# A dense step-by-patch pixel buffer for the patch products of a ViT tower, filled by VectorE and ScalarE

## The chip, the cores and the metric

One NeuronCore of one Trainium2 chip runs the whole kernel. The metric is the device time of one execution in microseconds (us), over three runs of the kernel before. All data are float32.

## What is computed

64 images of 3 x 224 x 224 pixels become tokens, pass a slice attention block and an encoder layer with a mixture of 8 experts, and leave as 64 x 65 x 128 numbers. The change touches the first step, the patch embedding; the rest matters through the engines that it shares.

```python
patches = X.reshape(B, C, 8, 28, 8, 28)
patches = patches.transpose(0, 2, 4, 1, 3, 5).reshape(B, 64, 3*28*28)
tokens = jnp.einsum('bpi,hi->bph', patches, W) + b
tokens = jnp.concatenate([cls, tokens], axis=1) * pos_embed
h = tokens
h = h + slice_attention(layernorm(h))      # 8 heads, 32 slices
y = layernorm(h)                           # 8-head self-attention, then
h = h + ffn_with_experts(y)                # top-1 of 8 experts, D=128, hidden 512
```

## The kernel before

**Groups and iterations.** The images are worked on in G = 16 groups of 4 (`GI`). A group's pixels are 28 rows of a patch on the partitions, three colours at partitions 0, 32 and 64, and in the free dimension 4 images x 8 patch rows x 224 columns. So one partition holds 256 patches of 28 columns each. Two such buffers, `xbuf[0]` and `xbuf[1]` (both are parts of the tile `arena`), take turns.

**Patch products.** The product over the 28 columns is done in 21 steps (`STEPS`), with all three colours on the partitions at once. The last 7 columns of each colour (`TAIL`) are copied by ScalarE to partitions 96 to 123 of the same buffer, in `pixel_tail` (L1173; the copy itself is the helper at L1181), so that step s holds column s of three colours and one tail column. The matmul at L896 reads its moving operand as `v[:, :, s]`: 256 patches, each 28 elements (112 bytes) from the next. Its result is in `ps_t`.

**The software pipeline.** Iteration i (`body`) runs the patch products of group i, stages A1, A2 and A3 of slice attention for groups i-1, i-2 and i-3, and stages F1 to F4 of the encoder layer for groups i-4 to i-7, 23 iterations in all (`LAST`). Each of the five engines has its own program with the same iterations, cut into 8 slots. In slot s PE issues one `scores` product (L907), a share of the patch products (`T_SLOT` = 2, 2, 2, 3, 3, 3, 3, 3 steps), four transposes (L916), the work of other stages, and four `contexts` products (L927). VectorE (DVE) in its slot takes the maximum of the scores (L1411), subtracts it (L1414), does its share of the other stages, and ends with the context's reciprocal and product (L1519, L1524, tile `cx`). PE's transposes of the next slot wait for that `cx`; PE's next `scores` wait for the subtraction. GpSimd (POOL) makes the masked keys `km` (L806), three small powers (L798), and three sums and products for the residual (L825, L836, L842). Each engine runs its own list strictly in order. From iteration 7 to 15 all stages are at work; from iteration 16 on there are no patch products. Iterations 0 to 7 are written out, 8 to 13 are a loop (`Fori`, L394), the rest is written out again. After that comes the expert stage (`*_tail`).

**Loads.** SyncE's queue (SP) loads the pixels of group i+2 in iteration i (`load_pixels`, L460), after the patch products of group i are done (semaphore `s_tok`). ScalarE copies the tail of group i in slots 1 and 3, and of group i+1 in slot 6.

**Other tiles.** `x_all` keeps the rows of the f1 norm for all 64 images; DVE writes it at L1393, ScalarE and GpSimd read it (L1217, L825). At the start it also holds weights.

## Time and profile before

| what | us |
|---|---|
| median of 3 runs (1095.68 to 1098.26) | 1097.05 |
| span of the profiled execution, first to last instruction | 1094.9 |
| what lies around the span: median less span | 2.1 |
| PE matmul busy | 997.4 (91%) |
| DVE busy | 616.1 (56%) |
| ACT busy | 482.8 (44%) |
| POOL busy | 391.5 (36%) |
| patch products (L896), 672 matmul records | 347.6 |

Of the profiled execution the span is on record, and of the runs the device times; the span stands 2.1 us under their median and 0.8 us under the fastest. A float32 matmul shows as two records, so 16 groups x 21 steps are 672. A record's duration runs to the modelled end of the result, and neighbours overlap: how fast a row of equal matmuls goes is seen from their total length, not from the mean.

### The profile page before, as it was taken

How to read it: one execution, taken by the hardware profiler on the slowest of the kernel's cores; microseconds unless marked ns; L12 is line 12 of the kernel's file. 1: busy time of each engine (PE TensorE's matmuls, PEld its weight loads, DVE VectorE, ACT ScalarE, POOL GpSimd, SP SyncE). 2: the span in 40 equal slices, each digit the busy share in tenths (PEclk: the TensorE clock that was granted, in tenths of full speed). 3: DMA queues.
4: the chain of work that ended last, by engine and by line, in shares of the span. 5: the costliest groups of instructions: out<-in, count | busy, mean ns of one | idle time of the engine just before them, and what ended most of it. 6: DMA issues, size and time to landing. Idle time of an engine off the chain costs nothing.

```text
span 1094.9 us, 20492 instructions
## 1 busy us (share of the span) xinstructions
PE 997.4 (91%) x6474; PEld 749.4 (68%) x6475; DVE 616.1 (56%) x2238; ACT 482.8 (44%) x1011; POOL 391.5 (36%) x495
## 2 busy tenths in 40 slices
PE   2999999999999999999999999999999988659881
PEld 2646666777777776767676767776887767558771
DVE  7134253564757475756565656657555565446662
ACT  1224444545445444454444544453434232138770
POOL 6010011122324233332323242424233244539995
PEclk8888999999999999999999999999758576569996
DMA  7852340421404040404041322000000050024334
GB/s 173 190 115 57 89 94 8 86 66 29 94 1 100 1 99 4 96 5 93 5 93 30 68 53 45 10 0 10 2 10 11 1 184 6 6 54 53 52 49 97
DMA packets 75734, 61.28 MB, mean 56 GB/s; under 512 B 8120, under 2 KB 72348, under 8 KB 75484
## 3 DMA queue, kind: packets, MB, share of 16 engines
q1 hardware_dynamic: 64684, 54.58, 21.1%
q0 software_dynamic: 7808, 4.83, 3.4%
q10 hardware_dynamic: 3184, 1.14, 0.6%
q8 instruction: 31, 0.51, 0.2%
q14 instruction: 27, 0.22, 0.1%
HBM read 51.45 MB, written 11.75 MB: 58 GB/s over the span
## 4 chain that ended last, share of the span: by engine, by line
PE 67%; issue 13%; POOL 11%; DVE 4%; DMA 2%; SPq 1%; ACT 1%; POOLq 0%; DVEq 0%
PE ps_t L896 26%; PE ps_a L940 5%; PE ps_e L927 5%; PE ps_s L907 5%; POOL rs_m L529 3%; PE ps_a L957 3%; PE ps_e L916 2%; PE ps_a L1054 2%; PE ps_a L1036 2%; PE ps_a L1094 2%; PE ps_a L971 2%; PE ps_f L964 2%; POOL rows_by_expert L853 2%; POOL km L806 2%; PE ps_a L1010 1%
## 5 line engine op out<-in xcount | busy, mean ns | idle before, releaser
L896 PE MATMUL ps_t<-arena,w_tok 128*128 128x256 f32 x672 | 347.6, 649 | 6.0 <-ACT arena L1181 6.0
L896 PEld LDWEIGHTS ps_t<-arena,w_tok 128*128 128x128 f32 x672 | 127.7, 205 | 89.1 <-issue 81.8
L1181 ACT ACTIVATE eT<-ps_e 65x260 f32<-65x260 f32 x128 | 49.0, 383 | 270.1 <-PE ps_e L916 269.5
L1519 DVE RECIPROCAL rcx<-ps_e 65x4 f32<-65x4 f32 x128 | 22.5, 176 | 177.1 <-PE ps_e L927 176.4
L806 POOL TENSOR_TENSOR km<-kT,head_mask 128x260 f32<-128x260 f32 x128 | 78.5, 622 | 103.8 <-PE ps_s L907 103.7
L798 POOL TENSOR_TENSOR rs_f<-ve_f,mhalf 65x4 f32<-65x4 f32 x32 | 32.7, 1021 | 205.3 <-DVE ve_f L1383 205.3
L916 PEld LDWEIGHTS ps_e<-ident,e 65*65 65x65 f32 x512 | 57.6, 161 | 70.8 <-issue 70.2
L1181 ACT ACTIVATE arena<-arena 28x1792 f32<-28x1792 f32 x48 | 90.9, 1893 | 30.2 <-DMA arena<-in_x 29.1
L927 PEld LDWEIGHTS ps_e<-va,eT 65*65 65x65 f32 x1024 | 82.5, 156 | 16.9 <-ACT eT L1181 8.0
L927 PE MATMUL ps_e<-va,eT 65*65 65x17 f32 x1024 | 88.8, 221 | 5.2 <-ACT eT L1181 4.9
L907 PE MATMUL ps_s<-km,qT 128*65 128x260 f32 x256 | 92.2, 445 | 0.8 <-POOL km L806 0.6
L862 POOL TENSOR_TENSOR w<-w,mx 65x512 f32<-65x512 f32 x32 | 33.4, 1044 | 160.2 <-DVE mx L1556 157.0
L1411 DVE TENSOR_REDUCE mx<-ps_s 65x4 f32<-65x260 f32 x128 | 53.3, 416 | 63.8 <-PE ps_s L907 63.1
L940 PE MATMUL ps_a<-wT,osb 128*128 128x65 f32 x512 | 73.6, 291 | 0.6 <-DVE osb L1541 0.6
L940 PEld LDWEIGHTS ps_a<-wT,osb 128*128 128x128 f32 x512 | 70.6, 210 | 2.3 <-DVE osb L1541 0.8
L916 PE MATMUL ps_e<-ident,e 65*65 65x65 f32 x512 | 59.1, 244 | 12.4 <-DVE cx L1524 11.6
L524 POOL DMA_INDIRECT h_rows<-osb,idx x40 | 65.1, 1628 | 9.7 <-issue 9.5
L853 POOL DMA_INDIRECT rows_by_expert<-ts,pos_i x64 | 60.4, 944 | 18.4 <-issue 18.4
L1212 ACT ACTIVATE e<-e 65x260 f32<-65x260 f32 x128 | 52.8, 413 | 10.1 <-DVE e L1414 8.2
L1414 DVE TENSOR_TENSOR e<-ps_s,mx 65x260 f32<-65x260 f32 x128 | 54.3, 425 | 5.1
L907 PEld LDWEIGHTS ps_s<-km,qT 128*65 128x65 f32 x256 | 34.9, 163 | 31.2 <-issue 30.2
L836 POOL TENSOR_TENSOR xr<-xr,g_bc 65x512 f32<-65x512 f32 x16 | 20.3, 1267 | 98.2 <-DVE xr L1393 98.2
(241 smaller groups left out, 1942.3 us busy)
## 6 DMA issues: line engine op xcount, KB each, us to landing
arena<-in_x SPq DMA_DIRECT2D x192, 196.0 KB
osb<-rows_by_expert SPq DMA_DIRECT2D x40, 66.0 KB, 2.0
h_rows<-h SPq DMA_DIRECT2D x16, 130.0 KB
out<-h_rows SPq DMA_DIRECT2D x1, 2080.0 KB, 8.5
arena<-in_L_ffn_W SPq DMA_DIRECT2D x1, 2048.0 KB, 8.8
arena<-in_L_tok_W SPq DMA_DIRECT2D x1, 1176.0 KB, 5.6
h_rows<-hT_all SPq DMA_DIRECT2D x2, 512.0 KB
rows_by_expert<-ts,pos_i POOLq DMA_INDIRECT x64, 2.2
```

What stands on the lines that cost most here:

```text
L524: pool.indirect_dma_start(h_dram, bass.IndirectOffsetOnAxis(ap=idx[:, d:d + 1], axis=0), zb[:, d, :], None, compute_op=ALU.add).then_inc(s ...
L806: nc.gpsimd.tensor_tensor(km[:, u % 2, :, :], kv, mv, ALU.mult).then_inc(s_km, 1)
L853: pool.indirect_dma_start(xs_dram, bass.IndirectOffsetOnAxis(ap=pos_i[:, 1 - p, b:b + 1], axis=0), ts[:, 1 - p, b, :], None).then_inc(s_sc ...
L896: mm = nc.tensor.matmul(ps_t[:, 0:GI * NPP], w_tok[:, s, :], v[:, :, s], start=(s == 0), stop=(s == STEPS - 1))
L907: nc.tensor.matmul(ps_s[0:S, 0:UW], qT[:, pq, b * S:(b + 1) * S], km[:, u % 2, :, :].rearrange("p h s -> p (h s)"), start=True, stop=True)\
L916: mm = nc.tensor.transpose(ps_e[0:S, h * S:(h + 1) * S], e2[:, u % 2, h * S:(h + 1) * S], ident[0:S, 0:S])
L927: mm = nc.tensor.matmul(ps_e[0:S, c0 + h * VW:c0 + (h + 1) * VW], eT[:, u % 2, h * S:(h + 1) * S], va[:, pq, b, hd * VW:(hd + 1) * VW], st ...
L940: mm = nc.tensor.matmul(ps_a3[:, b * S:(b + 1) * S], osb[:, b * HH + hh, jj * 128:(jj + 1) * 128], wT[:, pw, b * HH + hh, :], start=True, ...
L1181: nc.scalar.activation(dst, src, ACT.Copy).then_inc(s, 1)
L1212: nc.scalar.activation(e2[:, slot % 2, :], e2[:, slot % 2, :], ACT.Exp).then_inc(s_e2, 1)
L1411: v.tensor_reduce(mx2[:, slot % 2, :], sv, AX, ALU.max).then_inc(s_s2m, 1)
L1414: v.tensor_tensor(e2[:, slot % 2, :].rearrange("p (h n) -> p h n", h=UH), sv, mx2[:, slot % 2, :].unsqueeze(2).broadcast_to([S, UH, S]), A ...
```

## The change

It adds a tile `xd` of 128 partitions x 21 steps x 256 patches, in which the 256 patches of a step lie side by side, and the patch product reads `xd[0:KP, s, :]` (KP = 124) instead of every 28th element. DVE fills partitions 0 to 95 in 8 copies per group (`pixel_columns`): in slots 1 to 7 of iteration i parts 0 to 6 of group i+1, and part 7 in slot 0 of the next iteration. ScalarE fills partitions 96 to 123 in three copies per group, now in slots 4 and 6 (group i+1) and slot 0. For group 0 ScalarE does all 11. Each part waits until PE is done with it for the group before (`s_pt`). Pixel buffers come free by the copies (`s_xm`, `s_xq`), no longer by the products. To make room `x_all` becomes a ring of 4 groups, `x_ring`; the start's weights move to `h2`, `oxT` and `x_ring`. The loop is gone: all iterations are written out.

```diff
+    KP = 96 + PS
+    T_AT = [4, 6]
+    T_DONE = [4, 6, 8]
+    XR = 4
-        x_all = sb("x_all", [S, B, D])
+        x_ring = sb("x_ring", [S, XR * GI, D])
+        xd = sb("xd", [T128, STEPS, GI * NPP])
...
-        def bodies(eng, body, end=G, start=0):
-
-            for i in range(start, LOOP0):
-                body(i, i // 2, i % 2)
-            with eng.Fori(LOOP0 // 2, end // 2, 1) as j:
-                for p in range(2):
-                    body(j * 2 + p, j, p)
-            for i in range(end, LAST):
+        def bodies(eng, body, start=0):
+
+            for i in range(start, LAST):
                 body(i, i // 2, i % 2)
...
-            if not isinstance(g, int) or g >= 2:
-                upto(eng, s_tok, 1, g - 2)
+            if g >= 2:
+                eng.wait_ge(s_xm0, 8)
+                upto(eng, s_xm, 8, g - 3)
+                upto(eng, s_xq, C, g - 2)
...
                 for s in range(s0, s0 + n0_) if half == 0 else range(s0 + n0_, s0 + n_):
-                    if s % TAIL == 0:
-                        upto(pe, s_tail, C, g, s // TAIL + 1)
-                    mm = nc.tensor.matmul(ps_t[:, 0:GI * NPP], w_tok[:, s, :], v[:, :, s],
+                    if s == s0:
+                        if g == 0:
+                            pe.wait_ge(s_xm0, slot + 1)
+                        upto(pe, s_xm, 8, g - 1, slot + 1)
+                    if s == s0 or s % TAIL == 0:
+                        upto(pe, s_xq, C, g, s // TAIL + 1)
+                    mm = nc.tensor.matmul(ps_t[:, 0:GI * NPP], w_tok[0:KP, s, :], xd[0:KP, s, :],
                                           start=(s == 0), stop=(s == STEPS - 1))
...
-                copy(px[96:96 + PS, :, c * TAIL:(c + 1) * TAIL], px[32 * c:32 * c + PS, :, STEPS:PS], s_tail)
+                upto(act, s_pt, 8, g - 1, T_DONE[c])
+                px = xbuf[g % 2].rearrange("p (a n) -> p n a", n=PS)
+                copy(xd[96:96 + PS, c * TAIL:(c + 1) * TAIL, :], px[32 * c:32 * c + PS, STEPS:PS, :], s_xq)
...
+                    if slot == 0 and T and i > 0:
+                        pixel_columns(i, 7)
+                    if slot > 0 and on(i, -1):
+                        pixel_columns(i + 1, slot - 1)
+
+            def pixel_columns(g, k):
+
+                if k == 0:
+                    dve.wait_ge(s_x[g % 2], (g // 2 + 1) * 16 * C * GI)
+                s0, n = sum(T_SLOT[:k]), T_SLOT[k]
+                upto(dve, s_pt, 8, g - 1, k + 1)
+                px = xbuf[g % 2].rearrange("p (a n) -> p n a", n=PS)
+                v.tensor_copy(xd[0:96, s0:s0 + n, :], px[0:96, s0:s0 + n, :]).then_inc(s_xm, 1)
```

**Where the copies stand on DVE, in full iterations.** DVE's list from the end of slot 6 to the start of slot 0, in the kernel before:

```order
L1524 TENSOR_TENSOR cx<-ps_e,rcx 65x64
L1554 TENSOR_REDUCE mx<-w 65x16
L1556 RECIPROCAL mx<-mx 65x16
L388 REGISTER_ALU
L1411 TENSOR_REDUCE mx<-ps_s 65x4
L1414 TENSOR_TENSOR e<-ps_s,mx 65x260
L388 REGISTER_ALU
L1422 SCALAR_TENSOR_TENSOR hT<-ps_t,b_tok,posT 128x4x64
L1371 BN_STATS st_f<-h 65x6 x4
```

and the same place in the changed kernel (L1582 is the new copy, L1429 and L1432 are the old L1411 and L1414):

```order
L1544 TENSOR_TENSOR cx<-ps_e,rcx 65x64
L1588 TENSOR_REDUCE mx<-w 65x16
L1590 RECIPROCAL mx<-mx 65x16
L1582 COPY xd<-arena 96x768
L1429 TENSOR_REDUCE mx<-ps_s 65x4
L1432 TENSOR_TENSOR e<-ps_s,mx 65x260
L1440 SCALAR_TENSOR_TENSOR hT<-ps_t,b_tok,posT 128x4x64
```

Each slot now ends with a copy of 512 or 768 elements per partition, ahead of the next slot's maximum of the scores.

**The start on DVE.** From the last constant of the setup to the product `w_log` that PE's iteration 1 waits for, before:

```order
L1364 MEMSET zeros 1x8
L1422 SCALAR_TENSOR_TENSOR hT<-ps_t,b_tok,posT 128x4x64
L1572 TENSOR_TENSOR w_log<-ps_f,hT_all 128x256
L1576 COPY w_stp<-ps_a 128x1024
L1578 COPY km<-ps_a 128x512
```

and in the changed kernel:

```order
L1382 MEMSET zeros 1x8
L1582 COPY xd<-arena 96x512 x3
L1582 COPY xd<-arena 96x768 x3
L1440 SCALAR_TENSOR_TENSOR hT<-ps_t,b_tok,posT 128x4x64
L1582 COPY xd<-arena 96x768
L1606 TENSOR_TENSOR w_log<-ps_f,hT_all 128x256
L1610 COPY w_stp<-ps_a 128x1024
```

Seven of the eight copies of group 1 now stand ahead of `w_log`, six of them ahead of group 0's `hT`; the first waits for group 1's pixels.

## Rows read from the trace of the kernel before

**Rows 1.** The page: busy times, and the granted TensorE clock in 40 slices

```profile
PE 997.4 (91%) x6474; PEld 749.4 (68%) x6475; DVE 616.1 (56%) x2238; ACT 482.8 (44%) x1011; POOL 391.5 (36%) x495
...
PEclk8888999999999999999999999999758576569996
```

**Rows 2.** Windows, iterations 13 (looped) and 15 (written out): us, busy us (xcount)

```profile
core 0: us, PE busy (x) PEld busy (x) DVE busy (x) ACT busy (x) POOL busy (x), PEclk, DMA share, GB/s
598.50:650.10 51.60, 51.60 (x361) 37.70 (x360) 32.42 (x112) 25.01 (x50) 17.59 (x21) 1.00 0.24 52
701.60:753.20 51.60, 51.60 (x361) 37.70 (x360) 32.41 (x112) 23.32 (x49) 17.59 (x21) 1.00 0.02 5
```

**Rows 3.** Patch products: timeline of group 0 on PE; windows of L896 alone

```profile
25.17 19.90 PE L896 MATMUL ps_t<-arena,w_tok 128*128 128x256 f32 x42 [5.99 <-ACT arena L1181]
...
25.20:30.70 5.50, 5.50 (x12) 3.81 (x13) 0.50 0.13 33
30.70:44.90 14.20, 14.20 (x31) 6.11 (x30) 1.00 0.82 171
```

**Rows 4.** Dense moving operands: timeline of PE, and the window around the second

```profile
627.09 1.92 PE L971 MATMUL ps_a<-oxT,woutT 128*128 128x260 f32 x8
62.20 1.89 PE L1030 MATMUL ps_a<-w_log,xnT 128*65 128x256 f32 x4
...
58.00:64.80 6.80, 6.01 (x16) 4.06 (x17) 1.42 (x4) 2.38 (x2) 0.00 (x0) 0.50 0.99 205
```

**Rows 5.** Timeline of DVE: copies that read with a step of 28 elements

```profile
6.44 2.42 DVE L1332 COPY arena<-arena 128x588 f32<-128x588 f32 x1 [1.32 <-DMA arena<-in_L_tok_W]
...
9.04 3.46 DVE L1332 COPY arena<-arena 128x588 f32<-128x588 f32 x1
...
12.69 0.70 DVE L1332 COPY arena<-arena 128x588 f32<-128x588 f32 x1
13.31 0.34 DVE L1333 COPY arena<-arena 128x196 f32<-128x196 f32 x1
```

**Rows 6.** Timeline of POOL beside them; tile x_all in iteration 13 (min/median/max ns)

```profile
6.62 1.80 POOL L766 MEMSET osb<- 128x2048 f32 x1
...
10.17 1.89 POOL L780 MEMSET hT_all<- 128x1056 f32 x2
...
L1393 DVE TENSOR_SCALAR x_all<-h,mv_f,rs_f x4: 333/655/1193, 604.7 to 606.9; 65x128 f32 x4
L825 POOL TENSOR_TENSOR xr<-x_all,bo_bc x1: 1268/1268/1268, 604.5 to 604.5; 65x512 f32<-65x512 f32 x1
```

**Rows 7.** ScalarE: durations of the 48 tail copies (min/median/max ns), and 512 elements

```profile
L1181 ACT ACTIVATE arena<-arena x48: 1694/1987/2002, 23.3 to 729.1; 28x1792 f32<-28x1792 f32 x48
...
65.56 0.63 ACT L1256 ACTIVATE w<-w 65x512 f32<-65x512 f32 x1 [3.63 <-DVE w L1565]
```

**Rows 8.** Windows: PE's slots 5 to 0, 1 to 4; then DVE's

```profile
687.30:708.70 21.40, 21.40 (x147) 14.71 (x146) 15.32 (x46) 9.41 (x20) 9.91 (x12) 1.00 0.05 13
708.70:738.90 30.20, 30.20 (x216) 22.95 (x215) 17.21 (x67) 15.60 (x29) 7.68 (x10) 1.00 0.00 0
688.00:712.10 24.10, 24.10 (x168) 16.90 (x167) 18.52 (x61) 10.10 (x21) 11.24 (x14) 1.00 0.04 12
712.10:739.60 27.50, 27.50 (x195) 20.75 (x193) 14.02 (x53) 14.86 (x27) 6.36 (x8) 1.00 0.00 0
```

**Rows 9.** Window of iteration 16, the first without patch products

```profile
755.40:803.40 48.00, 42.19 (x320) 36.50 (x318) 31.84 (x110) 20.19 (x47) 17.69 (x21) 0.77 0.03 7
```

**Rows 10.** Timeline of the start: SP's pixel loads of groups 1, 2 and later; DVE, ACT

```profile
33.30 7.51 SPq L471 DMA_DIRECT2D arena<-in_x  x12
...
50.68 65.74 SPq L471 DMA_DIRECT2D arena<-in_x  x36
...
47.63 0.42 DVE L1572 TENSOR_TENSOR w_log<-ps_f,hT_all 128x256 f32<-128x256 f32 x1 [1.93 <-PE ps_f L1130]
...
77.09 0.48 DVE L1422 SCALAR_TENSOR_TENSOR hT<-ps_t,b_tok,posT 128x256 f32<-128x256 f32 x1 [6.21 <-PE ps_t L896]
...
48.95 1.69 ACT L1181 ACTIVATE arena<-arena 28x1792 f32<-28x1792 f32 x1 [19.89 <-DMA arena<-in_x]
```

More of the change, by code:

```diff
@@ L199, in vit_tower_kernel @@
         s_gapz = sem("blocks_zeroed")
-        s_tail = sem("pixel_tail_copied")
-        s_tok = sem("patch_products")
+        s_xm = sem("pixel_columns_dense")
+        s_xm0 = sem("first_pixel_columns_dense")
+        s_xq = sem("pixel_tail_dense")
+        s_pt = sem("patch_products_by_slot")
         s_hT = sem("tokens_transposed")
@@ L824, in body @@
                     upto(pool, s_t, 1, f3 - 1)
-                    nc.gpsimd.tensor_tensor(xr[:, :, :], part(x_all, f3, GI), bo_bc[:, :].unsqueeze(1).broadcast_to([S, GI, D]),
+                    nc.gpsimd.tensor_tensor(xr[:, :, :], part(x_ring, f3 % XR, GI), bo_bc[:, :].unsqueeze(1).broadcast_to([S, GI, D]),
                                             ALU.add).then_inc(s_xr, 1)
@@ L1216, in body @@
                             upto(act, s_xaTp, 1, f1 - 1)
-                            copy(xa[:, :, 0:D - 1], part(x_all, f1, GI)[:, :, 0:D - 1], s_xa)
+                            copy(xa[:, :, 0:D - 1], part(x_ring, f1 % XR, GI)[:, :, 0:D - 1], s_xa)
                     if slot == 1 and F1:
@@ L1297, in body @@
                         a.then_inc(s_osb, 1)
-                    if slot == 6 and T and (not isinstance(i, int) or i + 1 < G):
-                        pixel_tail((i + 1) // 2 + 1 if isinstance(i, int) else j + p + 1, 1 - p, 0)
                     if A3 and slot < 4:
@@ L1303, in body @@
                         copy(oxT[:, slot, :], ps_a3[:, 0:R], s_ox)
-                    if slot in (1, 3) and T:
-                        pixel_tail(i // 2 + 1 if isinstance(i, int) else j + 1, p, (slot + 1) // 2)
+                    if slot == 0 and T:
+                        pixel_tail(i, 2)
+                    if slot in T_AT and on(i, -1):
+                        pixel_tail(i + 1, T_AT.index(slot))
             act.wait_ge(s_gapz, 2)
-            bodies(act, body, G - 2)
+            bodies(act, body)
             act_tail(act)
@@ L1429, in body @@
                         if F1:
-                            norm_apply("f1", lambda b: part(x_all, f1 * GI + b, 1).rearrange("p o n -> p (o n)"),
+                            upto(dve, s_xr, 1, f1 - XR)
+                            upto(dve, s_xa, 1, f1 - XR)
+                            norm_apply("f1", lambda b: x_ring[:, (f1 % XR) * GI + b, :],
                                        h2[:, p, :, :], D, s_f1r, s_x2, f1)
```

54 lines of the change are left out of this document (30 added, 24 removed).

## The prediction

> **What bounds the kernel now.** I read the page first, then windows one iteration long. PE is busy for 91% of the span [rows 1], and in a full iteration for 51.60 of 51.60 us at full clock, while DVE has 32.4, ScalarE 25.0 and POOL 17.6 us of work [rows 2]. So from iteration 7 to 15 PE's own list sets the pace, and only what shortens it shortens the kernel. The same two windows show that the looped and the written-out iteration last the same 51.60 us with the same 361 matmul records: writing the loop out is worth nothing.
>
> Next, what a patch product costs PE. Group 0's 42 records take 19.90 us with nothing between them; less the last one's own 0.65 us, (19.90 - 0.65) / 41 = 0.470 us from one to the next. It does not depend on the clock: 12 records in 5.5 us at clock 0.50 (1.2 GHz), 31 in 14.2 us at 1.00 (2.4 GHz) [rows 3]. Products whose moving operand lies densely go (1.92 - 0.38) / 7 = 0.220 us apart for 260 columns, 0.217 for 256, at full clock, and (1.89 - 0.60) / 3 = 0.43 us at half [rows 4]. The difference in the code is the 112-byte step of the moving operand, so the present product is bound by reading it.
>
> **PE's gain.** 42 records per iteration, each 0.470 - 0.217 = 0.25 us sooner: 10.5 us, so that PE's list is 51.6 - 10.5 = 41.1 us, if the clock stays full. At half clock a dense record (0.43) gains only 0.04. The product now uses 124 partitions in place of 128, which changes no column count: nothing.
>
> **DVE's copies.** Eight per group, three of 512 and five of 768 elements per partition. The nearest rows are the setup copies that read with the same step of 28 elements: 588 elements in 0.70 us and 196 in 0.34 us when nothing is in the way, 0.94 ns per element over a base of 0.15 us [rows 5]. So 0.63 and 0.87 us, 3 x 0.63 + 5 x 0.87 = 6.2 us per iteration. The Trainium skill (VectorE: DVE Perf Modes, section on mode 2x_2P) says that a float32 copy inside SBUF moves two elements per cycle of 0.96 GHz. By that rule the eight copies would be 5376 / 2 / 0.96 = 2.8 us and 1.2 us of base, 4.0 us, and my sum would gain a further 13 us over 11 iterations; I hold with the rows, whose reading step is the same.
>
> **How far PE and DVE overlap.** An iteration has two halves [rows 8]. In slots 5, 6, 7 and 0 PE has 21.4 us and DVE, over its own four slots, 18.5; in slots 1 to 4 PE has 30.2 and DVE 14.0. Slots 5 to 0 hold 11 steps (22 records), slots 1 to 4 hold 10 (20 records). So PE: 21.4 - 5.5 = 15.9 and 30.2 - 5.0 = 25.2. DVE: 18.5 + 4 x 0.87 = 22.0 and 14.0 + 3 x 0.63 + 0.87 = 16.8. The two engines can be apart by about a slot only: PE's transposes in a slot wait for the `cx` that DVE writes late in its slot before, and PE's `scores` for DVE's subtraction. So each half goes at the pace of the slower engine: DVE in the first, PE in the second, 22.0 + 25.2 = 47.2 us. That is 4.4 us less than 51.6. If the halves could even out, 41.1 us would remain (10.5 less); that is the other bound.
>
> **Sum.** Iterations 5 to 15, 11 of them with the encoder stages on: 11 x 4.4 = 48 us. Iterations 2 to 4 lack those stages, DVE is lighter there; the bound is 10.5 us each, and since PE's list then no longer covers the chain of slice attention I take 8: 24 us. Iterations 0 and 1 gain nothing, because they wait for pixels: the tail copy of group 1 sat 19.89 us for its DMA, until 48.95 us [rows 10].
>
> **The start pays.** Six copies of group 1 stand ahead of group 0's `hT`, a seventh ahead of `w_log`. They start at 48.95 and take 5.4 us; `hT` and `w_log` add 0.9 us, so `w_log` ends at 55.3 in place of 48.05 (47.63 + 0.42), and iteration 1 starts some 3.5 us later. Then DVE's slot 1 waits for group 2's pixels. Their load is issued at 50.68; group 1's landed 15.65 us after its first issue (33.30 to 48.95), so 66.3 us. Behind that wait stand 6.2 us of copies and 5 us of group 0's softmax work, plus waits for PE: iteration 1 ends at about 80, against 77.1 [rows 10]. Cost 3 us. SP's own order is unchanged, and the loads of later groups are released by copies, an iteration earlier than the products released them: nothing.
>
> **ScalarE.** The three tail copies take 1.7 to 2.0 us each, now with a reading step of 28 throughout. Bounds: 1.7 (as the fastest today) and 3.4 (twice that); I take 1.9. ScalarE's list becomes 25 to 30 us of 47, hidden by DVE and PE; if PE came down to 41 it would still be hidden. Group 0's eight column copies on ScalarE are 3 x 0.63 + 5 x 0.84 = 6.1 us and three tails 5.7 [rows 7]: group 0 is then dense at 23.3 + 11.8 = 35 us, hidden by the wait for group 1 until 48.95.
>
> **The clock.** PE now idles in DVE's half. Where it idled before, in iteration 16, the granted clock was 0.77 [rows 9]. I charge 7 us over the kernel: one stretch at half clock in each iteration, mostly beneath DVE's half. Total: 48 + 24 - 3 - 7 = 62 us off the span of 1094.9, so 1033; the runs' median stands 2.1 us over the span, hence **1035 us**. The ring for `x_all` waits for readers three iterations back: nothing.
>
> **Rivals.**
> *PE alone stays the bound.* If DVE runs ahead in slots 1 to 4 and PE's patch products fill its waits, an iteration is 42 us: 11 x 9.5 + 3 x 9 - 3 = 129, so 968 us. For it: DVE's total, 38.8, is under 41.1. Against: the order within a slot. Chance 0.10.
>
> *The port rival.* Two of the three free-standing setup copies took 2.42 and 3.46 us in place of 0.70, and each ended 0.4 us after a run of POOL memsets; `x_all<-h` took 333 to 1193 ns while POOL's L825 (1268 ns) ran [rows 5, 6]. So a DVE copy inside SBUF stands still while POOL works. At 17.6 us of POOL work per iteration in operations of 0.6 to 1.3 us, each of the 8 copies may lose 0.6 us: 5 us, some 2.8 of it in DVE's half. An iteration is 50.0: 11 x 1.6 + 3 x 6 - 3 - 7 = 26, so 1071 us. Chance 0.20. The Trainium skill (SBUF - State Buffer, section on the two separate sides) has it as a rule that speaks against this change: VectorE in a two-port mode and GpSimd lock one pair of ports, and the one that comes second waits for the other's whole instruction. The trace agrees for VectorE waiting; no row before shows POOL's masks waiting for VectorE.
>
> *The clock, which ends slower.* In iteration 16 PE had 42.19 us of busy time in 48.00 and a mean clock of 0.77, though at full clock its list without patch products is 51.6 - 42 x 0.47 = 31.9 us. If the new gaps bring every iteration to 0.77, PE's list is 41.1 / 0.77 = 53.4 us, 1.8 more than today: 14 x 1.8 + 3 = 28, so 1125 us. It decides once the mean clock is under 41.1 / 51.6 = 0.80. For it: PE idles some 6 of 47 us, as much as in iteration 16. Against: patch products now fill part of those gaps with products twice as dense in time, and what half clock lengthens on PE also closes its gaps. Chance 0.13.
>
> *The step of the moving operand is not the cause.* Then records stay 0.47 apart and the copies only add waits: about 1100. Rows 4 speak against it. Chance 0.04.
>
> **How the numbers follow.** My forecast has 0.53, with 1015 to 1060 as its own range (7.5 us per iteration saved to 2.6). Below it lies the PE-bound case (0.10), above it the port case to 1071 (0.20), then the clock case (0.13). The range 988 to 1104 leaves out the far ends of both. A measurement tells 0.2%, 2.2 us, from no change. Faster: 0.52 of the forecast, 0.10, 0.17 of the port case and 0.01 of the rest, 0.80. Slower: most of the clock case, 0.04 for the step, 0.16 together. Same: 0.04.
>
> **What would show it.** Right: patch records 0.217 us apart where the clock is 1.00; copies of 0.63 and 0.87 us; full iterations near 47 us, with PE idle in slots 5 to 0 behind DVE's `cx` and none in slots 3 and 4; `w_log` at 55 us. Wrong: iterations of 42 us without PE gaps (first rival); copies of 1.2 us and more, or `km` later (port); PEclk under 0.8 in iterations 5 to 15 (clock); records still 0.47 apart.

## The result, and the profile after

The changed kernel has a median of 1089.49 us over 8 runs (1087.78 to 1093.77), the kernel before, on the same chip, 1095.66 over 8 (1092.07 to 1098.26): the ratio is 0.9949, with a 95% interval of 0.993 to 0.9968. It is faster by half a per cent, 6 us, where I had forecast 62. The time lies in the range I gave, in its upper part, but the forecast of the size failed. The profiled execution took 1087.78 us, with a span of 1085.6. The medians here are over all of a kernel's runs, the ratios over those that were not in the slower of the program's two states.

The page, busy time and granted clock, to be read against [rows 1]:

```profile
span 1085.6 us, 19938 instructions
PE 926.6 (85%) x6474; PEld 800.8 (74%) x6475; DVE 730.7 (67%) x2358; ACT 568.1 (52%) x1019; POOL 394.1 (36%) x495
...
PEclk9788869888988989898989898989858665569996
```

PE's busy time fell by 71 us, but the row of nines under PEclk has become a row of 8 and 9: between iterations 5 and 15 the clock now falls once in every iteration. Windows of iteration 13 (before, 51.60 us [rows 2]), cut where the clock changes:

```profile
core 0: us, PE busy (x) PEld busy (x) DVE busy (x) ACT busy (x) POOL busy (x), PEclk, DMA share, GB/s
594.40:602.10 7.70, 6.07 (x53) 5.06 (x52) 7.45 (x25) 3.25 (x8) 3.54 (x4) 1.00 0.01 3
602.10:612.30 10.20, 10.20 (x51) 8.99 (x50) 9.08 (x31) 6.31 (x9) 1.79 (x2) 0.50 0.45 101
612.30:645.60 33.30, 31.23 (x261) 27.16 (x259) 23.28 (x65) 19.98 (x33) 12.48 (x15) 1.00 0.23 51
```

In the first stretch PE is idle for 1.63 of 7.70 us while DVE is full (7.45). Then follow 10.2 us at 1.2 GHz in which PE is busy throughout, then the rest at 2.4. The iteration lasts 51.20 us, 0.4 less than before. Iterations 5 to 15 together, in the kernel before and in the changed one:

```profile
191.20:755.40 564.20, 564.20 (x3873) 410.70 (x3871) 348.97 (x1179) 272.28 (x525) 181.13 (x217) 1.00 0.21 48
187.40:745.70 558.30, 520.88 (x3871) 451.52 (x3870) 425.44 (x1266) 317.80 (x524) 183.95 (x218) 0.89 0.20 45
```

They are 5.9 us shorter. PE has 43 us less of busy time in them, and is idle for 37 us where it never was before.

The copies, in instructions by their forms, to be read against [rows 5] and [rows 7]:

```profile
L1194 ACT ACTIVATE xd<-arena 28x1792 f32<-28x1792 f32 x48 | 167.4, 3488 | 13.1 <-DMA arena<-in_x 12.3
L1582 DVE COPY xd<-arena 96x768 f32<-96x768 f32 x75 | 115.8, 1546 | 3.1 <-PE ps_t L902 3.0
L1582 DVE COPY xd<-arena 96x512 f32<-96x512 f32 x45 | 27.6, 623 | 25.5 <-DMA arena<-in_x 25.1 <-PE ps_t L902 0.5
```

The copy of two steps (512 elements) takes 0.62 us, as forecast; the one of three steps (768) 1.55 and not 0.87; ScalarE's tail 3.49 and not 1.9. And PE's patch products at full clock, in its timeline:

```profile
381.87 1.08 PE L902 MATMUL ps_t<-xd,w_tok 124*128 124x256 f32 x4
383.83 1.46 PE L902 MATMUL ps_t<-xd,w_tok 124*128 124x256 f32 x6
```

At full clock a dense record follows the one before it after about 0.2 us (two more records add 0.38 us here, and 0.43 to the 1.03 us that a row of four takes elsewhere), where it was 0.47 [rows 3]. So PE's part of the bargain came true. Last, what PE waits for in iteration 13 (us in total, times, longest; `e` is the subtracted scores and `cx` the context, both by VectorE, and `eT` is ScalarE's copy of PE's transposed `e`, which the `contexts` products need):

```profile
PE ps_e L922 <- DVE cx L1544: 1.8, 2, 1.4
PE ps_s L913 <- DVE e L1432: 1.1, 1, 1.1
PE ps_e L933 <- ACT eT L1194: 0.4, 1, 0.4
PE ps_a L1067 <- DVE oT L1424: 0.3, 1, 0.3
```

Where the gain went can be read slot by slot. The table gives the lengths of the eight slots of one full iteration, from one `scores` product to the next in PE's timeline, for the two kernels and for experiments that follow below (us). Each trace is one execution, and can lie off its kernel's median: those with zero products, by slot room and with copies in the gaps are the shortest of their runs.

| kernel (iteration) | 0 | 1 | 2 | 3 | 4 | 5 | 6 | 7 | all |
|---|---|---|---|---|---|---|---|---|---|
| before (13) | 4.9 | 6.0 | 5.3 | 9.7 | 9.2 | 6.1 | 4.2 | 6.2 | 51.6 |
| changed (13) | 6.0 | 8.3 | 6.1 | 8.3 | 7.7 | 5.5 | 3.0 | 6.4 | 51.2 |
| changed + zero products (11) | 6.2 | 7.3 | 4.3 | 8.3 | 7.7 | 5.5 | 3.0 | 6.4 | 48.6 |
| no copies (12) | 4.1 | 5.6 | 5.3 | 8.3 | 7.7 | 4.6 | 2.7 | 5.2 | 43.5 |
| copies in light half (11) | 5.6 | 6.6 | 4.3 | 8.5 | 7.7 | 5.5 | 3.0 | 6.3 | 47.5 |
| by slot room (12) | 3.9 | 5.2 | 5.3 | 8.7 | 7.7 | 5.6 | 3.0 | 5.5 | 44.9 |
| the same, three-step copies (12) | 4.1 | 5.6 | 5.3 | 8.7 | 7.7 | 10.6 | 4.5 | 4.7 | 51.2 |
| copies in the gaps (12) | 4.1 | 5.6 | 5.5 | 8.3 | 7.7 | 4.6 | 2.7 | 5.2 | 43.7 |

In the changed kernel slots 3 to 6 are 4.7 us shorter than before. Slots 0, 1, 2 and 7 are 4.4 us longer, and slot 1, where the clock falls to half, most of all.

### The profile page after: what moved, and what is told of

Same layout as the page of the kernel before. It is cut to its first block, busy times and chain, and to the rows that moved or that the text cites. A ratio compares the mean times of both kernels' runs of the same rounds, so it can differ in the third digit from the quotient of the medians.

```text
span 1085.6 us, 19938 instructions
## 1 busy us (share of the span) xinstructions
PE 926.6 (85%) x6474; PEld 800.8 (74%) x6475; DVE 730.7 (67%) x2358; ACT 568.1 (52%) x1019; POOL 394.1 (36%) x495
## 3 DMA queue, kind: packets, MB, share of 16 engines
q10 hardware_dynamic: 3184, 1.14, 0.6%
## 4 chain that ended last, share of the span: by engine, by line
PE 47%; DVE 22%; issue 12%; POOL 8%; SPq 5%; DMA 2%; ACT 2%; POOLq 0%; DVEq 0%; ACTq 0%
PE ps_t L902 7%; PE ps_a L946 5%; DVE xd L1582 4%; PE ps_s L913 4%; PE ps_e L933 4%; PE ps_a L963 4%; POOL rs_m L532 3%; PE ps_a L1060 3%; PE ps_a L977 3%; PE ps_a L1042 2%; PE ps_e L922 2%; DVE bd L1533 2%; SPq L474 2%; PE ps_a L1016 2%; PE ps_f L970 2%
## 5 line engine op out<-in xcount | busy, mean ns | idle before, releaser
L902 PE MATMUL ps_t<-xd,w_tok 124*128 124x256 f32 x672 | 210.2, 436 | 16.3 <-ACT xd L1194 16.3
L1194 ACT ACTIVATE xd<-arena 28x1792 f32<-28x1792 f32 (+2 forms) x56 | 178.2, 3193 | 13.1 <-DMA arena<-in_x 12.3
L1582 DVE COPY xd<-arena 96x512 f32<-96x512 f32 (+1 forms) x120 | 143.3, 1200 | 28.6 <-DMA arena<-in_x 25.1
L902 PEld LDWEIGHTS ps_t<-xd,w_tok 124*128 124x128 f32 x672 | 133.8, 216 | 37.2 <-issue 11.2
L913 PE MATMUL ps_s<-km,qT 128*65 128x260 f32 x256 | 97.7, 469 | 12.5 <-DVE e L1432 10.3
L933 PE MATMUL ps_e<-va,eT 65*65 65x17 f32 x1024 | 94.5, 228 | 10.1 <-ACT eT L1194 9.9
L933 PEld LDWEIGHTS ps_e<-va,eT 65*65 65x65 f32 x1024 | 87.5, 165 | 18.4 <-ACT eT L1194 14.6
L946 PE MATMUL ps_a<-wT,osb 128*128 128x65 f32 x512 | 84.5, 319 | 0.6 <-DVE osb L1561 0.6
L946 PEld LDWEIGHTS ps_a<-wT,osb 128*128 128x128 f32 x512 | 81.3, 238 | 1.7 <-DVE osb L1561 0.8
L1230 ACT ACTIVATE e<-e 65x260 f32<-65x260 f32 x128 | 53.0, 414 | 47.2 <-DVE e L1432 45.7
L1429 DVE TENSOR_REDUCE mx<-ps_s 65x4 f32<-65x260 f32 x128 | 53.5, 418 | 28.2 <-PE ps_s L913 27.9
L1194 ACT ACTIVATE gn<-ps_a 128x1024 f32<-128x1024 f32 (+1 forms) x32 | 32.7, 1021 | 53.0 <-PE ps_a L1042 35.9
L1432 DVE TENSOR_TENSOR e<-ps_s,mx 65x260 f32<-65x260 f32 x128 | 54.3, 424 | 4.4
```

The source lines that it names most:

```text
L902: mm = nc.tensor.matmul(ps_t[:, 0:GI * NPP], w_tok[0:KP, s, :], xd[0:KP, s, :], start=(s == 0), stop=(s == STEPS - 1))
L913: nc.tensor.matmul(ps_s[0:S, 0:UW], qT[:, pq, b * S:(b + 1) * S], km[:, u % 2, :, :].rearrange("p h s -> p (h s)"), start=True, stop=True)\
L933: mm = nc.tensor.matmul(ps_e[0:S, c0 + h * VW:c0 + (h + 1) * VW], eT[:, u % 2, h * S:(h + 1) * S], va[:, pq, b, hd * VW:(hd + 1) * VW], st ...
L946: mm = nc.tensor.matmul(ps_a3[:, b * S:(b + 1) * S], osb[:, b * HH + hh, jj * 128:(jj + 1) * 128], wT[:, pw, b * HH + hh, :], start=True, ...
L1194: nc.scalar.activation(dst, src, ACT.Copy).then_inc(s, 1)
L1429: v.tensor_reduce(mx2[:, slot % 2, :], sv, AX, ALU.max).then_inc(s_s2m, 1)
```

## The experiments

The theories after the first reading were: **A**, the copies' size (1.55 us in VectorE's full half) holds the gain; **B**, the half-clock stretch does; later **F**, ScalarE's tail copies stand in front of `eT`. All ratios are to the kernel before, run on the same chip; the changed kernel's own is 0.9949, and experiments are compared by their ratios, since the chips differ.

### Four first cuts: each charge alone

VectorE's walk turned, patches outermost and steps innermost:

```diff
-                px = xbuf[g % 2].rearrange("p (a n) -> p n a", n=PS)
-                v.tensor_copy(xd[0:96, s0:s0 + n, :], px[0:96, s0:s0 + n, :])
+                px = xbuf[g % 2].rearrange("p (a n) -> p a n", n=PS)
+                v.tensor_copy(xd[0:96, s0:s0 + n, :].rearrange("p s a -> p a s"), px[0:96, :, s0:s0 + n])
```

> The eight copies of VectorE walk the patches outermost and the steps innermost: it reads runs of 2 or 3 neighbouring elements (one patch's steps) and writes with a step of 256 elements, and the odd count no longer stands outermost. Everything else is the changed kernel's. Theory A (the size of the 768-element copies, 1.46 to 1.60 us where I forecast 0.87, is what keeps VectorE's half long, and comes from the order of the walk): the 768-element copies fall to 0.9 us, 5 x 0.65 = 3.3 us less VectorE work per iteration, iterations fall by 2 to 3 us, the kernel by 20 to 35 us. Theory B (the half-clock stretch of 10.2 us in each iteration costs the gain): the copies may fall, but the iteration stays within 1 us of 51.2, the kernel within 10 us, since PE still has its gap and its slow stretch. Rival C (the writing step costs what the reading step saved): copies at or over 1.5 us, 512-element copies up from 0.62, kernel slower.

Measured: 1073.08 us, ratio 0.9775 (0.9736 to 0.9815). The three-step copies take 0.99 us in the mean, 0.94 in the median and 0.82 at the least. Most full iterations last 50.4 to 52.1 us, with 6.8 us at half clock in place of 10.2. Against A's 2 to 3 us per iteration this is little, and it fits neither theory alone: shortening the copies by 2.8 us per iteration freed some 0.4 (iterations 5 to 15 last 553.5 us in place of 558.3). Of the 12 us by which the profiled execution is shorter, 8 lie before iteration 5.

The same turn for ScalarE's tails alone:

```diff
-                copy(xd[96:96 + PS, c * TAIL:(c + 1) * TAIL, :], px[32 * c:32 * c + PS, STEPS:PS, :], s_xq)
+                copy(xd[96:96 + PS, c * TAIL:(c + 1) * TAIL, :].rearrange("p s a -> p a s"), px[32 * c:32 * c + PS, :, STEPS:PS], s_xq)
```

> Only ScalarE's three tail copies walk patches outermost, so that it reads 7 neighbouring elements at a time and writes with a step of 256. If the reading step of 28 elements is what makes them 3.5 us, they go back to 1.7 to 2.0 us, 3 x 1.6 = 4.8 us less ScalarE work per iteration. Theories A and B both leave the steady iteration within 0.5 us of 51.2, since ScalarE has over 20 us to spare there; the start gains up to 3 us where group 0 is made dense by ScalarE. If instead ScalarE's wait chain (slice attention) sets the iteration, it falls by over 1 us.

Measured: 1087.32 us, ratio 0.9892 (0.9838 to 0.9946), not told apart from the changed kernel's. The tail copies did not go back to 2 us:

```profile
L1194 ACT ACTIVATE xd<-arena 28x1792 f32<-28x1792 f32 x48 | 155.9, 3248 | 14.3 <-DMA arena<-in_x 13.5
```

With runs of seven on both sides the copy took 1.99 us [rows 7], with a step of 28 in reading 3.49, with a step of 256 in writing 3.25. One stepping side is enough to make it slow, and a copy that turns patch by step into step by patch always has one.

No copies after group 0 (all products then read group 0's pixels, so the output is not the right one, and the loads wait for the products alone):

```diff
+                if g > 0:
+                    return
...
-                v.tensor_copy(xd[0:96, s0:s0 + n, :], px[0:96, s0:s0 + n, :]).then_inc(s_xm, 1)
```

> Leaves out all copying into the dense buffer after group 0: the patch products of all groups read group 0's dense pixels, and the loads wait for the products only. This gives PE's gain without the copies' price. Theory A (copies' size holds the gain): VectorE's work is 9.4 us less per iteration than in the changed kernel and the iteration goes to PE's list, 41 to 44 us, so 960 to 1000 us. Theory B (the clock holds it): PE's list is 41.1 us at full clock, but with any remaining gap the granted clock has half-clock stretches, the iteration stays at 46 us or more and the kernel over 1020 us, with a mean clock of 0.9 or less in the steady part.

Measured: 994.96 us, ratio 0.9059 (0.9011 to 0.9106). Window of iteration 12:

```profile
477.00:520.50 43.50, 42.11 (x363) 36.59 (x361) 32.25 (x111) 19.30 (x46) 17.63 (x22) 1.00 0.29 64
```

The dense operand is worth 9.4% to this kernel when nothing pays for it, and the clock is full in this iteration although PE has gaps of 1.4 us in it. The copies cost 8.9 of the 9.4 points.

Zero products, six per iteration, added to the open sum where PE waits:

```diff
+                    if slot == 7 and s == STEPS - 1 and on(i, 5):
+                        filler(FILL)
...
+            def filler(n):
+                for _ in range(n):
+                    nc.tensor.matmul(ps_t[:, 0:256], zt[:, :], woutT[:, 0:2, :].rearrange("p a n -> p (a n)"),
+                                     start=False, stop=False)
...
+                        if T and slot == 1:
+                            filler(FILL)
```

> Adds six products of 128x128 zeros by 256 columns per iteration (all iterations with the stages on) to the open patch sum: three ahead of the scores of slot 1 and three ahead of the last patch step of slot 7, where PE waits for VectorE in the changed kernel; they add zero. On PE they are 6 x 0.22 = 1.3 us more work, none elsewhere. Theory B (the clock): the half-clock stretch shortens or goes, the mean clock in the steady part rises from 0.90 to 0.95 or more, and the iteration is 1 to 4 us shorter in spite of the added work. Theory A (VectorE's copies alone): the iteration stays within 0.5 us of 51.2 or gets up to 1.3 us longer, at whatever clock.

Measured: 1073.48 us, ratio 0.9767 (0.9718 to 0.9816): 1.8 points (some 20 us) off by adding work. PEclk on the page, and then the window of iteration 11:

```profile
PEclk9788879899999999999999899998857755569996
```

```profile
479.10:527.70 48.60, 45.24 (x371) 39.25 (x370) 39.84 (x120) 29.51 (x49) 17.65 (x21) 1.00 0.25 56
```

The copies are as long as in the changed kernel (DVE has 39.8 us in both), and the iteration is 2.6 us shorter at a clock of 1.00, with 1.3 us more for PE to do. It is one of the best: iterations 7 to 14 last 48.2 to 51.4 us, 49.5 in the mean, and where they are long a stretch at half clock is left. So B's charge is real; with it gone, 5 us stay between this iteration and one without copies.

### Sums of the two, and what the lock on POOL costs

> Both earlier walks together: VectorE's columns and ScalarE's tails, patches outermost. After the run with VectorE's walk alone (its copies 0.87 us, ScalarE's tails 3.5 us, PE waiting for eT) there are two theories of what held it near 51 us. Theory D (ScalarE's tail copies delay eT): with them 0.3 us shorter each (3.2 us, as in the run with ScalarE alone), the iteration falls by at most 1 us, 1060 to 1073. Theory E (POOL, whose operations grew from 1.02 to 1.3 us beside VectorE's new walk): no change, 1070 to 1078.

Both turned walks together: 1060.00 us, ratio 0.9673 (0.9632 to 0.9715), at the lower end of D's range and 1% better than VectorE's walk alone. So ScalarE's tails matter once VectorE's copies are short.

Three-step copies cut in two pieces:

```diff
+                if n == 3:
+                    v.tensor_copy(xd[0:96, s0:s0 + 2, :], px[0:96, s0:s0 + 2, :])
+                    s0, n = s0 + 2, 1
```

> Steps stay outermost, but each copy of three steps is cut in a copy of two and one of one. If the 1.55 us belongs to three steps outermost as such (an odd count), the two pieces take 0.62 + 0.36 = 0.98 us, 2.9 us less VectorE work per iteration, and POOL's operations stay at 1.02 us since none of these copies locks it out; the kernel comes to 1060 to 1075. If it belongs to the place of the data (where the three-step copies write or read), the pieces stay slow: two-step pieces over 0.7 us, and the kernel at 1085 to 1092.

Measured: 1073.68 us, ratio 0.981 (0.9794 to 0.9827). The size came as expected, 0.62 and 0.38 us when nothing is in the way, so two instructions together are shorter than the one they replace. The full iterations did not get shorter: in the trace, which is of the longest run of this kernel (1082.79 us), they last 50.5 to 52.0 us with 6.8 us at half clock in most. And POOL did not stay as it was. DVE and POOL in their timelines, iteration 12:

```profile
544.26 0.64 DVE L1583 COPY xd<-arena 96x512 f32<-96x512 f32 x1
544.83 0.38 DVE L1585 COPY xd<-arena 96x256 f32<-96x256 f32 x1
583.66 1.14 DVE L1583 COPY xd<-arena 96x512 f32<-96x512 f32 x1
```

```profile
544.20 1.92 POOL L802 TENSOR_TENSOR rs_f<-ve_f,mhalf 65x4 f32<-65x4 f32 x1 [2.35 <-DVE ve_f L1401]
565.97 1.00 POOL L802 TENSOR_TENSOR rs_f<-ve_f,mhalf 65x4 f32<-65x4 f32 x1 [8.12 <-DVE ve_f L1401]
583.24 1.05 POOL L866 TENSOR_TENSOR w<-w,mx 65x512 f32<-65x512 f32 x1 [3.37 <-DVE mx L1593]
```

The power `rs_f` takes 1.92 us when two copies run at its start, 1.00 without; and a copy that comes 0.4 us after a POOL operation's start takes 1.14 us in place of 0.62 and ends 0.5 us after it. Each side waits for the other (which of two that start within 0.1 us came first can't be read from these rows). The three-step copy does not take part: in the changed kernel the 75 of them last 1.46 to 1.60 us whatever POOL does, and `rs_f` has a mean of 1.02 us.

> The even copies together with the six zero products per iteration. If clock and copies' size are two separate charges they add: 16 us off for the filler as measured alone, 15 to 30 off for the copies, 1045 to 1060. If they are one (a shorter copy closes the gap that costs the clock), no better than the better of the two, 1060 to 1073.

Even copies and zero products together: 1067.68 us, ratio 0.9765 (0.9746 to 0.9785), no better than the zero products alone. The iterations are at 51 us again with 6.8 us at half clock. The two charges do not add, and the trace shows where the gap has gone. ScalarE and PE in slot 1 of iteration 12, and PE's one wait on the list:

```profile
531.45 3.47 ACT L1207 ACTIVATE xd<-arena 28x1792 f32<-28x1792 f32 x1
534.94 0.38 ACT L1207 ACTIVATE eT<-ps_e 65x260 f32<-65x260 f32 x1
...
535.38 1.06 PE L944 MATMUL ps_e<-va,eT 65*65 65x17 f32 x8 [2.79 <-ACT eT L1207]
```

```profile
PE ps_e L944 <- ACT eT L1207: 3.6, 2, 2.8
```

With VectorE out of the way PE reaches slot 1 sooner and waits there 2.8 us for an `eT` that stands behind ScalarE's tail copy; the clock is at half from 534.2 to 541.0. The zero products lie in slot 7 and ahead of slot 1, where PE no longer idles. The even copies alone and VectorE's turned copies show the same wait of 2.8 us.

### Which copies cost what

```diff
+                if g > 0:
+                    return
```

(in `pixel_tail`; and, in the other run, no `pixel_columns` after group 0; both leave the output wrong, as they read group 0's rows)

> The changed kernel without ScalarE's tail copies after group 0: the products' tail rows are group 0's (the output differs for that). VectorE's copies are as in the changed kernel. Splits the 102 us between the changed kernel and the one without any copies. Theory A (VectorE's copies hold the gain): 1060 to 1085, most of the price stays. Theory F (ScalarE's tails hold it): 1000 to 1040.

> The changed kernel without VectorE's column copies after group 0: the products' column rows are group 0's. ScalarE's tail copies are as in the changed kernel. Theory A: 1000 to 1025, an iteration of 44 to 46 us. Theory F: 1045 to 1080, with the gaps behind eT in slots 5, 7 and 1 still there.

Measured: without the tails 1081.76 us, ratio 0.9869 (0.98 to 0.9938); without the columns 1037.91, ratio 0.9514 (0.9465 to 0.9564). From the kernel without copies (-9.4%), the columns alone take back 8.1 points (not told apart from both), the tails alone 4.6, both together 8.9. A is borne out for the first, but 1037.9 lies outside A's 1000 to 1025, and outside F's 1045 to 1080. PE's longest waits in a full iteration, without the tails and then without the columns:

```profile
PE ps_e L921 <- DVE cx L1544: 1.8, 2, 1.4
PE ps_s L912 <- DVE e L1432: 1.4, 2, 1.1
```

```profile
PE ps_e L930 <- ACT eT L1191: 3.6, 2, 2.8
```

Each engine's copies hold PE up by themselves, and each hides what the other's cost. Whoever takes away only one sees half of the price or less.

### Moving the copies

VectorE's columns out of slots 6, 7 and 0, cut as above:

```diff
-                    if slot == 0 and T and i > 0:
-                        pixel_columns(i, 7)
-                    if slot > 0 and on(i, -1):
-                        pixel_columns(i + 1, slot - 1)
+                    if 1 <= slot <= 4 and T and i > 0:
+                        pixel_columns(i, slot + 3)
+                    if 2 <= slot <= 5 and on(i, -1):
+                        pixel_columns(i + 1, slot - 2)
```

> The even copies, and VectorE's eight column copies moved out of slots 6, 7 and 0: k4 to k7 of a group in slots 1 to 4 of its own iteration, just ahead of their products, k0 to k3 of the next group in slots 2 to 5. The heavy half then holds one copy in place of four. If the model of two halves holds (each at the pace of the slower engine), slots 5 to 0 go from some 24 to 20 us and slots 1 to 4 stay PE's at 25 to 26 at full clock: 45 to 47 us per iteration, 1010 to 1045 in all, and the clock stays at 1.00 for most of it, for PE's gaps are shorter. If ScalarE's 3.5 us tails or the clock hold the iteration instead, it stays over 49 us and the kernel over 1060.

Measured: 1062.41 us, ratio 0.9678 (0.9649 to 0.9706), a gain, but over the 1010 to 1045 expected from the halves. Full iterations of 47.5 us where the clock is at half for 3 us or so (its mean 0.96 to 0.97), of 50.5 to 53.4 where it is for longer. ScalarE's timeline shows why slots 5 and 7 stayed long:

```profile
514.46 3.52 ACT L1195 ACTIVATE xd<-arena 28x1792 f32<-28x1792 f32 x1
518.01 0.38 ACT L1195 ACTIVATE eT<-ps_e 65x260 f32<-65x260 f32 x1
...
523.51 3.46 ACT L1195 ACTIVATE xd<-arena 28x1792 f32<-28x1792 f32 x1
527.00 0.38 ACT L1195 ACTIVATE eT<-ps_e 65x260 f32<-65x260 f32 x1
```

`eT` comes the moment the tail copy ends, both times. PE waits for `eT` 1.8 us in this iteration. The tails cut in nine pieces of two or three steps, about one per slot:

```diff
-    T_AT = [4, 6]
-    T_DONE = [4, 6, 8]
+    A_STEP = [0, 3, 5, 7, 10, 12, 14, 17, 19, 21]
+    A_SLOT = [3, 4, 5, 6, 7, 8, 9, 10, 10]
+    A_FREE = [2, 3, 4, 5, 5, 6, 7, 8, 8]
```

> The run before with the copies in the light half, and ScalarE's three tail copies of 3.5 us cut in nine of two or three steps (estimates from the same rate, 1.0 and 1.5 us), about one per slot, each at its slot's end. Theory F (the tail copies stand ahead of eT on ScalarE: in the kernel with the copies in the light half, one from 514.5 to 518.0 us and one from 523.5 to 527.0 each end where eT begins, and PE waits for eT): PE's waits for eT fall, slots 5 and 7 go from 5.5 and 6.3 us to some 4.8 and 5.4, an iteration with the full clock from 47.5 to 45 to 46, and since the gaps get shorter the half-clock stretches get rarer: 1020 to 1045 in all. If ScalarE's order is not what holds PE (VectorE's chain is as late), the slots stay within 0.3 us and the kernel within 8 us of 1062.

Measured: 1051.21 us, ratio 0.9637 (0.9585 to 0.9689); the interval overlaps with that of the run before it. The waits for `eT` went (none in the iteration from 418.3 us) and the iteration became 47.2 us, but 1051 is over the 1020 to 1045 expected. Slot 7 came out at 7.2 us and not 5.4: PE still waits 1.4 us for `cx` in it, and in most iterations 3.4 to 6.8 us at half clock begin after that wait; iterations 5, 7 and 12 (the last two of 53 us) had 20.5. F was right on the wait and wrong on its worth.

Then each piece was put where its engine has room, read from the busy time by slot: VectorE's columns in pieces of two steps (and one of one) in slots 1 to 4, ScalarE's away from slots 5 and 0:

```diff
+    A_SLOT = [4, 6, 7, 9, 10, 11, 11, 12, 12]
+    A_EARLY = [5, 7, 8]
...
+    E_STEP = [0, 2, 4, 6, 8, 9]
+    E_SLOT = [1, 2, 3, 4, 4]
+    E_FREE = [1, 2, 3, 4, 4]
+    L_STEP = [9, 11, 13, 15, 17, 19, 21]
+    L_SLOT = [2, 2, 3, 3, 4, 4]
```

(`E_` are the steps of the next group, `L_` those of the iteration's own; slots 8 and up are the next iteration's.)

> Copies where the slots have room: VectorE's in pieces of two steps (one of one), 2, 5, 5 and 5 steps in slots 1 to 4 and none in slots 5, 6, 7 and 0 (17 of 21; the last four of the 21 are in slot 4's pieces of 2 and 2 beside its 1); ScalarE's nine tail pieces moved so that slots 5 and 0 hold none and 3 and 4 hold five, three of these ahead of the slot's other work. Eleven copies at 0.62 and 0.38 us are 6.6 us of VectorE per iteration. If VectorE's and ScalarE's order in slots 5 to 7 is what is left of the loss (against 4.6, 2.7 and 5.2 us in those slots without copies, the run with light half and short tails had 5.0, 3.5 and 7.2), these three slots return to within 0.6 us of the former in sum and the iteration to 44 to 46 us, the kernel to 1010 to 1040. If POOL's waits for the two-port copies take the place (km late), slots 2 and 3 get longer by what slots 5 to 7 save, and the kernel stays within 8 us of 1051.

(The steps by slot are miscounted in that text: by the tables they are 2, 6, 6 and 7.) Measured: 1011.73 us, ratio 0.9264 (0.923 to 0.9298), in the range expected (single runs 997.5 to 1016.0), with iterations of 44.9 us and a full clock from iteration 5 to 15 but for two short stretches. The next run has columns in copies of four steps, and settles the size:

```diff
+    E_STEP = [0, 4, 8, 9]
+    E_SLOT = [2, 4, 4]
+    L_STEP = [9, 13, 17, 21]
+    L_SLOT = [2, 3, 4]
```

> As the run by slot room, but VectorE's columns in copies of four steps (0 to 3, 4 to 7, 8, 9 to 12, 13 to 16, 17 to 20). This tells what makes a three-step copy 1.55 us: if it is the odd count outermost, four steps take 4 x 0.267 + 0.09 = 1.16 us; if it is a count over two, or the length, they take 2.1 us. Time of the kernel within 8 us of the run by slot room in the first case, over 10 us longer in the second.

```profile
L1601 DVE COPY xd<-arena 96x1024 f32<-96x1024 f32 x75 | 80.9, 1109 | 28.0 <-DMA arena<-in_x 27.9
L1601 DVE COPY xd<-arena 96x256 f32<-96x256 f32 x15 | 5.8, 384 | 0.0
```

Measured: 1008.00 us, ratio 0.9198 (0.9166 to 0.9231). Four steps take 1.11 us, less than three do. One, two and four steps cost 1.1 to 1.5 ns per element, three steps 2.0: it is neither the length nor a count over two.

> As the run by slot room, with three of the zero products (0.65 us in all) ahead of the last patch step of slot 7. If half-clock stretches still cost there, the mean clock rises and the kernel is 5 to 15 us shorter than without; if the clock is already full in most iterations, it is within 5 us either way.

Zero products on top of the placement by room: 1016.77 us, ratio 0.9261 (0.9213 to 0.931), no difference in the ratio. The clock is 1.00 from 179 to 684 us, and the iteration 46.0 us in place of 44.9: with the small gaps the clock is full in nearly all of these iterations anyhow, and the products are only work.

The placement by room with the changed kernel's own copies of two and three steps:

> As the run by slot room (995 to 1016, median 1011.7), but with the changed kernel's own copies of two and three steps in slots 1 to 4: 2 in slot 1, 2 + 3 in slot 2, 2 + 3 in slot 3, 3 + 3 + 3 in slot 4. They are 3 x 0.62 + 5 x 1.55 = 9.6 us where the pieces of two were 6.6 us. If place is what counts and size only costs where VectorE is full, slot 4 holds 4.7 us of copies at VectorE's 2.9 of other work in 7.7 us and overruns a little into slot 5: 1 to 2 us per iteration, 1020 to 1045. If size costs wherever it is, all 3.0 us show: 1045 to 1065. POOL's km is not lengthened by the three-step ones (theory: they take one port).

Measured: 1076.11 us, ratio 0.9832 (0.9784 to 0.988), worse than either case expected. The waits of PE in one iteration, and DVE and POOL by their forms:

```profile
PE ps_a L1078 <- DVE oT L1442: 3.2, 1, 3.2
```

```profile
566.66 4.48 DVE L1601 COPY xd<-arena 96x768 f32<-96x768 f32 x3
571.07 0.41 DVE L1442 TENSOR_TENSOR oT<-oT,hT_all 128x260 f32<-128x260 f32 x1
```

```profile
L1601 DVE COPY xd<-arena 96x768 f32<-96x768 f32 x75 | 114.3, 1555 | 0.0
L818 POOL TENSOR_TENSOR km<-kT,head_mask 128x260 f32<-128x260 f32 x128 | 78.6, 623 | 80.4 <-PE ps_s L924 80.4
```

Three copies in a row at slot 4's end, 4.48 us, hold up the sum `oT`, PE waits 3.2 us for it, and a stretch of 10.2 us at half clock begins in that wait: slot 5 is 10.6 us. Three microseconds more of copies cost 6.3 us per iteration. `km` at 623 ns against 765 in the run by slot room shows the other side: the three-step form leaves POOL alone.

Size and place do not add. In the old order even copies were worth 1.4 points; in the old sizes the new order, with the tails cut, was worth 1.2 (0.9949 to 0.9832); both together are worth 6.9 (to 0.9264).

Last, with the copies of four steps, slot 4's are put ahead of `cx`, into the 4.0 us in which DVE is idle there, and ScalarE's pieces of slot 4 into its idle time. That idle time, in the kernel with four-step copies:

```profile
482.79 0.18 DVE L1557 RECIPROCAL rcx<-ps_e 65x4 f32<-65x4 f32 x1 [4.00 <-PE ps_e L944]
```

```diff
-    A_SLOT = [4, 6, 7, 9, 10, 11, 11, 12, 12]
-    A_EARLY = [5, 7, 8]
+    A_SLOT = [4, 6, 7, 9, 10, 11, 11, 11, 11]
+    A_EARLY = [5, 0]
...
+                    if slot == 4:
+                        columns(i, slot)
                     if C_:
```

> As the run with four-step copies (median 1008), with slot 4's copies of VectorE ahead of its cx, where it sits idle for 4.0 us, in place of behind it, and ScalarE's three tail pieces of slot 4 moved into its 2.5 us of idle time ahead of eT (two at the end of slot 3, one ahead of slot 4's other work). If the order in slot 4 is what makes PE wait 1.1 us for oT in slot 5 (6.0 us where it has 4.6 without copies), slot 5 goes to 5.0 or less, the iteration from 44.8 to 43.8 and the kernel to 985 to 1002. If not, 1004 to 1012, or over it when the copies delay cx.

Measured: **992.71 us** (986.63 to 998.80, 6 runs), ratio **0.9072** (0.9034 to 0.911). Page and windows of iterations 11 and 12:

```profile
span 984.9 us, 20019 instructions
...
PEclk9789999999999999999999999988585755589996
```

```profile
472.30:516.00 43.70, 42.10 (x361) 36.58 (x361) 37.81 (x117) 31.12 (x55) 19.94 (x22) 1.00 0.29 63
428.90:472.30 43.40, 42.02 (x361) 36.49 (x360) 37.83 (x117) 31.12 (x55) 19.85 (x22) 1.00 0.29 63
```

DVE has 5.6 us and ScalarE 11.8 us more per iteration than without copies, and the iteration is the same within 0.3 us: 43.3 to 43.7 us against 43.4 to 43.6 from iteration 7 to 15. All of the copying is hidden. Nothing of the computation is left out here: this kernel is 9.3% faster than the kernel before, and 8.8% than the changed one (0.9072 / 0.9949).

## Why the prediction was wrong, by its own steps

**The sum that failed.** 11 x 4.4 = 48 us for iterations 5 to 15, less 7 for the clock, measured 5.9. Three steps of it were wrong: the price of the copies, how far the engines overlap, and where the half clock falls.

**What bounded the kernel, and PE's gain: right.** PE was the bound, the stepping operand was its cause, and dense records come after 0.2 us and not 0.47. The kernel without copies gives PE's list as 42.1 us busy in 43.5, where I had 41.1.

**DVE's copies: the term that was mis-sized.** Eight copies were to take 6.2 us per iteration and took 3 x 0.62 + 5 x 1.55 = 9.6. Two steps were right; three steps cost 0.68 us more each. My rows, 588 elements in 0.70 us and 196 in 0.34, were good for the reading step and said nothing of the shape, and I stretched one line through both. The Trainium skill (VectorE: DVE Perf Modes, section on mode 2x_2P), which I drew on for the best case, also states the condition: the outermost dimension must be even, or the same for source and destination. The destination of a three-step copy is 768 neighbours; if they count as one dimension, which is my reading and was not tried by itself, the source's outermost is 3 and the destination's 768. By that rule it falls back to one port, and one, two and four steps do not; the 1.55 us against 1.11 for four, and the free POOL beside it, agree. A three-step copy with even and equal outermost dimensions was only run in the turned walk, where both have 256: 0.94 us in the median and 0.82 at the least, about my line's 0.87.

**ScalarE's tails: mis-sized too,** 3.49 us against 1.9, just over my upper bound of 3.4; I had argued that they were "hidden by DVE and PE", and they were hidden only behind VectorE's longer wait. They cost 4.6 points by themselves. The mistake was to compare an engine's total (29.5 of 51 us) with the iteration; what counts is what is queued behind a 3.5 us copy, here `eT`. Group 0's copies on ScalarE took 21.2 us in place of 11.8 and ended at 44.6. I had them hidden until 48.95, but PE waited 5.3 us for the last of them, and its product `ps_a<-ident,hT` in iteration 1 came at 57.1 in place of 51.8, as late as in the kernel where only these copies are left (57.6).

**How far PE and DVE overlap.** The sum of the halves failed in the half I had called safe. Slots 5, 6, 7 and 0 took 20.9 us, even less than my 22.0, in spite of the longer copies; with these my own rule would have given 18.5 + 4 x 1.55 = 24.7. So this half did not go at DVE's pace. In [rows 8] DVE's four slots end 3.4 us after PE's, so that DVE's surplus of this half reaches PE in slot 1; how the rest is shared was not measured. Slots 1 to 4, PE's own, took 30.4 in place of 25.2: slots 3 and 4 are as forecast 2.9 us shorter, slots 1 and 2 are 3.1 us longer. In them lies the half-clock stretch, with the waits for `e` and `cx`.

**The clock: the step with the largest share.** The full iteration came out 4.0 us over my 47.2. I did foresee one half-clock stretch in each iteration, but charged 7 us in all, since it would lie "mostly beneath DVE's half". It lies behind that half: PE's gaps are in slots 7 and 0 and ahead of slot 1's `scores`, and the clock falls 1.6 us into slot 1, in the half in which PE was to set the pace. The zero products show its price as 2.6 us in the best iterations and 1.7 in the mean of 7 to 14, with 1.3 us of added work in each. With the clock full the iteration is 48.6 us, near my 47.2. Neither charge alone is the cause. The copies' size and place make the gaps, and the half clock follows them. Zero products alone gave 1.8 points, turned copies 1.7, even copies 1.4, and even copies with zero products 1.8, for with either of VectorE's shorter copies PE waits 2.8 us for `eT` behind ScalarE's tail and the clock falls all the same. The half clock went, and PE's gaps shrank to some 2 us, only with even sizes, cut tails and a place by each slot's room. My clock rival (mean clock 0.77, slower) had the right mechanism and too much of it: the mean is 0.90 from 250 to 735 us, a window over most of the full iterations, above the 0.80 below which it would have decided.

**Iterations 2 to 4.** Forecast 24 us, measured 4.4 (from `ps_a<-ident,hT` of iteration 2 to that of 5, 113.9 us before and 109.5 after). Even without copies it is 100.2. PE's list is not the bound there, and my 8 of 10.5 per iteration was unfounded.

**The start.** Iteration 2 starts 1.1 us later than before, forecast 3; `w_log` ends at 57.1, forecast 55.3.

**The port rival** (1071 us) did not come in the changed kernel, but as soon as the copies had an even form it did, in both directions, as my [rows 6] had shown one of. It was masked by the very shape that made the copies slow.

## What to carry to other kernels

When work moves from one engine to another to relieve the bound, price the helper's instruction in its exact shape, and place it by what is queued behind it in each slot, not by the engine's total: copying the same data cost this kernel 8.9% in one set of sizes and places and nothing in another, and here neither the sizes nor the places alone brought much. Measure a copy of three runs apart from one of two or four: here three took longer than four. And when TensorE, so far busy throughout, first gets idle time, look for where its clock falls and what it does in the microseconds after that, for the charge falls there.
